# The chosen rows of the second batch: summed on TensorE instead of by scatter-add

## The edit

Scatter-add remains for the first batch (two tiles per expert). For the second batch VectorE builds, per tile, a matrix of 128 x 1024 in bfloat16 that holds a 1 where a row's token number equals the column's number. It splits the scaled float32 result into three bfloat16 parts (high, middle, low). TensorE multiplies each 128 x 128 block of the matrix with each part and accumulates over all experts in two PSUM banks: 8 token tiles x 2 row tiles x 3 parts = 48 matmuls per expert, each with a weight load. At the end VectorE adds x to the two banks and SyncE stores the second batch in two halves of 256 KB; the store of x ahead of the stage is for the first batch alone. The inner product has three PSUM banks instead of four, the transposes one instead of two, and the loops over experts are unrolled. GpSimd writes the column numbers once, in the routing stage.

```diff
+            pool.iota(r.numbers[:], pattern=[[1, S]], base=S, channel_multiplier=0,
+                      allow_small_or_imprecise_dtypes=True)
...
-            sp.dma_start(out.rearrange("b (t p) d -> p (b t) d", p=P), c.x[:]).then_inc(stored, 16)
+            sp.dma_start(out[0].rearrange("(t p) d -> p t d", p=P), c.x[:, 0:TPB, :]).then_inc(stored, 16)
...
     TILES = B * 2
+    OWN = 2
+    U_RING = 3
+    PARTS = 3
...
-        u_ps = [s.psum(f"u_ps{i}", [P, BANK]) for i in range(FC)]
-        xT_ps = [s.psum(f"xT_ps{i}", [P, BANK]) for i in range(2)]
+        u_ps = [s.psum(f"u_ps{i}", [P, BANK]) for i in range(U_RING)]
+        xT_ps = s.psum("xT_ps", [P, BANK])
         y_ps = [s.psum(f"y_ps{i}", [P, TILES, D]) for i in range(2)]
+        acc = [s.psum(f"acc{i}", [P, TPB // 2, D]) for i in range(2)]
...
+            for half in range(2):
+                t0 = half * TPB // 2
+                sp.wait_ge(summed, half + 1)
+                sp.dma_start(out[1].rearrange("(t p) d -> p t d", p=P)[:, t0:t0 + TPB // 2, :],
+                             sums[:, t0:t0 + TPB // 2, :]).then_inc(kept, 16)
...
-                for i in range(TILES):
+                for i in range(OWN):
                     pool.indirect_dma_start(out=out_rows, out_offset=index(e, i), in_=y_out[e % RING][:, i, :],
                                             in_offset=None, compute_op=ALU.add).then_inc(added, 16)
...
+            def combine(e):
+                pe.wait_ge(placed, e + 1)
+                pe.wait_ge(split_done, e + 1)
+                for t in range(TPB):
+                    for i in range(OWN):
+                        for part in range(PARTS):
+                            last = pe.matmul(acc[2 * t // TPB][:, t % (TPB // 2), :],
+                                             place[e % 2][:, i, t * P:(t + 1) * P], y_parts[e % 2][:, part, i, :],
+                                             start=False, stop=(e == NE - 1 and t % (TPB // 2) == TPB // 2 - 1
+                                                                and i == OWN - 1 and part == PARTS - 1))
...
+            for e in range(NE):
+                if e + 1 < NE:
+                    inner(e + 1)
+                if e + 2 < NE:
+                    turn(e + 2)
+                outer(e)
+                if e >= 1:
+                    combine(e - 1)
+            combine(NE - 1)
...
+            def find_places(e):
+                if e >= 2:
+                    dve.wait_ge(combined, e - 1)
+                for i in range(OWN):
+                    last = dve.tensor_scalar(place[e % 2][:, i, :], r.numbers[:], token_f[:, e, i:i + 1], None,
+                                             ALU.is_equal)
+                last.then_inc(placed, 1)
...
+                hi, mid, lo = (y_parts[e % 2][:, part] for part in range(PARTS))
+                link(dve.tensor_copy(hi, y_rest[:]))
+                link(dve.tensor_tensor(y_rest[:], y_rest[:], hi, ALU.subtract))
+                link(dve.tensor_copy(mid, y_rest[:]))
+                dve.tensor_tensor(lo, y_rest[:], mid, ALU.subtract).then_inc(split_done, 1)
+                dve.wait_ge(split_done, e + 1)
...
+            for e in range(NE):
+                find_places(e)
+                if e + 2 < NE:
+                    x_copy(e + 2)
+                y_copy(e)
+            for half in range(2):
+                t0 = half * TPB // 2
+                dve.wait_ge(combined, NE + half)
+                dve.tensor_tensor(sums[:, t0:t0 + TPB // 2, :], acc[half][:], c.x[:, TPB + t0:TPB + t0 + TPB // 2, :],
```

More of the change, by code:

```diff
@@ L1679, in __init__ @@
         self.staged = [s.sem(f"staged{i}") for i in range(RING)]
+        self.numbers = s.sbuf("token_numbers", [P, S], F16)
         self.slots = nc.dram_tensor("slots", [B, NE, TOPK], mybir.dt.uint32).ap()
@@ L1894, in chosen_experts @@
 def chosen_experts(core, c, ins, r, out):
-    LOOPS = NE // RING
     TILES = B * 2
-    out_rows = out.rearrange("b s d -> (b s) d")
+    OWN = 2
+    U_RING = 3
+    PARTS = 3
     with core.scope() as s:
@@ L1904, in chosen_experts @@
         w_up, w_down, staged = r.w_up, r.w_down, r.staged
-        y_out = [s.sbuf(f"y_out{i}", [P, TILES, D], F32) for i in range(RING)]
+        y_out = [s.sbuf(f"y_out{i}", [P, OWN, D], F32) for i in range(RING)]
+        y_rest = s.sbuf("y_rest", [P, OWN, D], F32)
+        y_parts = [s.sbuf(f"y_parts{i}", [P, PARTS, OWN, D], BF16) for i in range(2)]
+        place = [s.sbuf(f"place{i}", [P, OWN, S], BF16) for i in range(2)]
+        token_f = s.sbuf("token_f", [P, NE, OWN], F32)
+        zeros = s.sbuf("zeros", [P, BANK], BF16)
+        sums = s.sbuf("sums", [P, TPB, D], F32)
         xT = [s.sbuf(f"xT{i}", [P, BANK], F32) for i in range(2)]
         hidden = [s.sbuf(f"hidden{i}", [P, FC, BANK], F32) for i in range(2)]
-        u_ps = [s.psum(f"u_ps{i}", [P, BANK]) for i in range(FC)]
-        xT_ps = [s.psum(f"xT_ps{i}", [P, BANK]) for i in range(2)]
+        u_ps = [s.psum(f"u_ps{i}", [P, BANK]) for i in range(U_RING)]
+        xT_ps = s.psum("xT_ps", [P, BANK])
         y_ps = [s.psum(f"y_ps{i}", [P, TILES, D]) for i in range(2)]
+        acc = [s.psum(f"acc{i}", [P, TPB // 2, D]) for i in range(2)]
         gathered = [s.gpsimd_dma_sem(f"gathered{i}") for i in range(RING)]
         added = s.gpsimd_dma_sem("added")
-        x_turned, x_ready, upped, gelued, y_ready, y_copied, y_free = (
-            s.sem(n) for n in ("x_turned", "x_ready", "upped", "gelued", "y_ready", "y_copied", "y_free"))
+        (x_turned, x_ready, upped, gelued, y_ready, y_copied, y_scaled, split, split_done, placed, combined, cleared,
+         summed, kept) = (
+            s.sem(n) for n in ("x_turned", "x_ready", "upped", "gelued", "y_ready", "y_copied", "y_scaled", "split",
+                               "split_done", "placed", "combined", "cleared", "summed", "kept"))
         block = s.block()
@@ L1918, in _ @@
         def _(sp):
[L1919 to L1922, removed]
+            for e in range(RING, NE):
+                sp.wait_ge(y_ready, e - RING + 1)
+                load_expert(sp, ins, r, e, e % RING)
+            for half in range(2):
[3 more added lines that the diff above has]
+                             sums[:, t0:t0 + TPB // 2, :]).then_inc(kept, 16)
+            sp.wait_ge(kept, 32)
         @block.gpsimd
         def _(pool):
+            out_rows = out.rearrange("b s d -> (b s) d")
             def index(e, i):
@@ L1930, in gather @@
                 if e >= RING:
-                    pool.wait_ge(y_copied, e - RING + 1 + 2)
+                    pool.wait_ge(y_copied, e - RING + 1)
                 for i in range(TILES):
@@ L1940, in _ @@
                     gather(e + RING - 1)
-                pool.wait_ge(y_copied, e + 1 + 2)
+                pool.wait_ge(y_scaled, e + 1)
                 if e >= 1:
-                    pool.wait_ge(added, 16 * TILES * e)
-                    pool.sem_inc(y_free, 1)
-                for i in range(TILES):
+                    pool.wait_ge(added, 16 * OWN * e)
+                for i in range(OWN):
                     pool.indirect_dma_start(out=out_rows, out_offset=index(e, i), in_=y_out[e % RING][:, i, :],
@@ L1947, in _ @@
                                             in_offset=None, compute_op=ALU.add).then_inc(added, 16)
-            pool.wait_ge(added, 16 * TILES * NE)
+            pool.wait_ge(added, 16 * OWN * NE)
         @block.tensor
         def _(pe):
-            def turn(it, k):
-                e = RING * it + k
-                pe.wait_ge(gathered[k % RING], (it + k // RING + 1) * (16 * TILES))
-                pe.wait_ge(x_ready, e + 1)
-                for i in range(TILES):
-                    last = pe.transpose(xT_ps[k % 2][:, i * P:(i + 1) * P], rows[k % RING][:, i, 0:D], c.identf[:])
-                last.then_inc(x_turned, 1)
@@ L1960, in inner, with turn @@
[L1960 to L1963, removed]
+            def turn(e):
+                pe.wait_ge(gathered[e % RING], (e // RING + 1) * (16 * TILES))
+                if e >= 1:
+                    pe.wait_ge(x_ready, e)
+                for i in range(TILES):
+                    last = pe.transpose(xT_ps[:, i * P:(i + 1) * P], rows[e % RING][:, i, 0:D], c.identf[:])
+                last.then_inc(x_turned, 1)
@@ L1964, in inner @@
+            def inner(e):
+                pe.wait_ge(staged[e % RING], (e // RING + 1) * 32)
+                pe.wait_ge(x_ready, e + 1)
                 for f in range(FC):
-                    pe.wait_ge(gelued, FC * e + f + 1)
-                    pe.matmul(u_ps[f][:], w_up[k % RING][:, f * P:(f + 1) * P], xT[k % 2][:],
+                    n = FC * e + f
+                    if n >= U_RING:
+                        pe.wait_ge(gelued, n - U_RING + 1)
+                    pe.matmul(u_ps[n % U_RING][:], w_up[e % RING][:, f * P:(f + 1) * P], xT[e % 2][:],
@@ L1967, in inner, with outer @@
                               start=True, stop=True).then_inc(upped, 1)
```

(71 more changed lines are left out.)

## The program it belongs to

```python
scores = jnp.einsum('ntd,ed->nte', x, gate_w)
probs = jax.nn.softmax(scores, axis=-1)
g, m = jax.lax.top_k(probs.transpose(0, 2, 1), k)          # k = 256
xin = x[batch_idx, m]
h = jnp.einsum('nekd,edf->nekf', xin, w1)
h = jax.nn.gelu(h, approximate=False)
h = jnp.einsum('nekf,efd->nekd', h, w2)
out_tok = g[..., None] * h
out = jnp.zeros((n, t, d), dtype=x.dtype).at[batch_idx, m].add(out_tok)
return out
...
x = x + gb * _L1_ffn_ref(h, L1_ffn_gate_w, L1_ffn_w1, L1_ffn_w2)
```

## Where the time went without the edit

| what | value |
|---|---|
| time, median of 3 runs | 1380.58 us (1376.88 to 1382.67) |
| the profiled execution's own time | 1377.07 us |
| its span | 1375.3 us |
| PE busy | 1102.9 us (80%), 8841 instructions |
| DVE busy | 834.7 us (61%) |
| ACT busy | 689.9 us (50%) |
| POOL busy | 316.3 us (23%), 319 instructions |
| mean granted TensorE clock | 0.917 |
| last stage | first gather at 1255.8 us, last scatter-add issued until 1367.2 us |

### One profiled run, no edit

The page is one execution under the profiler, slowest core; times in us unless marked ns, Lnnn a source line. Parts: engine busy times, 40 slices in busy tenths (PEclk is TensorE's granted clock), DMA queues, the critical chain, the costliest instruction groups (busy, mean ns, idle before and its releaser), DMA issues. The chain is left out here.

```text
span 1375.3 us, 26507 instructions
## 1 busy us (share of the span) xinstructions
PE 1102.9 (80%) x8841; PEld 697.6 (51%) x8841; DVE 834.7 (61%) x1720; ACT 689.9 (50%) x1578; POOL 316.3 (23%) x319
## 2 busy tenths in 40 slices
PE   5868999999895999999958798588888887512872
PEld 3435666777443666777636687432333322401552
DVE  6965777777495777777733233688888870462110
ACT  2885666666286666666622112336777776301310
POOL 2860000000285000000014001481211112005675
PEclk9988999999998999999987999799999999555996
DMA  4003223220002123222012795122200000311432
GB/s 145 1 24 100 62 63 96 88 61 0 1 1 76 47 69 105 75 61 61 0 27 70 213 275 167 33 32 37 28 1 2 1 2 2 97 33 25 86 55 24
DMA packets 80451, 80.68 MB, mean 59 GB/s; under 512 B 10177, under 2 KB 63345, under 8 KB 80241
## 3 DMA queue, kind: packets, MB, share of 16 engines
q1 hardware_dynamic: 70256, 71.61, 18.5%
q0 software_dynamic: 6656, 6.43, 2.9%
q10 hardware_dynamic: 3456, 1.57, 0.4%
HBM read 34.22 MB, written 8.47 MB: 31 GB/s over the span
## 5 line engine op out<-in xcount | busy, mean ns | idle before, releaser
L609 DVE TENSOR_REDUCE negmax<-score 128x1 f32<-128x128 f32 (+7 forms) x256 | 193.9, 758 | 134.9 <-PE score L555 133.1
L642 ACT ACTIVATE prob<-score,negmax 128x128 f32<-128x128 f32 (+7 forms) x256 | 191.0, 746 | 68.0 <-DVE negmax L609 65.5
L1551 ACT ACTIVATE PT<-st 128x512 f32<-128x512 f32 (+3 forms) x384 | 162.9, 500 | 63.1 <-PE st L1453 61.7
L552 PE MATMUL score<-Ks,Qs 128*128 128x512 f16 (+3 forms) x768 | 172.4, 335 | 25.3 <-DMA Vs<-V 21.4
L397 POOL TENSOR_TENSOR turned<-by_cos,by_sin 128x256 f32<-128x256 f32 x128 | 112.9, 902 | 304.9 <-DVE by_sin L372 302.7
L582 PE MATMUL ctx_ps<-probT,Vs 128*64 128x128 f32 x2304 | 178.4, 283 | 0.0
L566 PE MATMUL probT_ps<-identf,prob 128*128 128x128 f32 x1152 | 171.3, 276 | 0.0
L1602 DVE TENSOR_REDUCE parts<-mx 128x2 f32<-128x1024 f32 (+3 forms) x160 | 137.4, 900 | 25.0 <-PE mx L1434 24.0
L598 ACT COPY probT<-probT_ps 128x128 f32<-128x128 f32 (+2 forms) x192 | 81.6, 425 | 125.3 <-PE probT_ps L566 125.3
L582 PEld LDWEIGHTS ctx_ps<-probT,Vs 128*64 128x64 f32 x2304 | 120.9, 136 | 39.1 <-issue 37.2
L566 PEld LDWEIGHTS probT_ps<-identf,prob 128*128 128x128 f32 x1152 | 124.0, 141 | 14.5 <-issue 2.1
(11 more groups left out here) (269 smaller groups left out, 1735.3 us busy)
## 6 DMA issues: line engine op xcount, KB each, us to landing
w_up<-L_ffn_W SPq DMA_DIRECT2D x48, 256.0 KB, 3.3
Qs<-Qp SPq DMA_DIRECT2D x16, 512.0 KB, 3.2
Qs<-Qp SPq DMA_DIRECT2D x32, 256.0 KB, 4.8
Ks<-Kp SPq DMA_DIRECT2D x16, 512.0 KB, 5.3
Vs<-V SPq DMA_DIRECT2D x16, 512.0 KB, 5.9
w_down<-L_ffn_W SPq DMA_DIRECT2D x24, 256.0 KB, 3.8
w_up<-L_ffn_w SPq DMA_DIRECT2D x8, 256.0 KB, 3.8
w_down<-L_ffn_w SPq DMA_DIRECT2D x8, 256.0 KB, 4.2
```

The costliest lines, as they stand in the source:

```text
L552: pe.matmul(out[:, k0:k1], Qs[a][:, order, h, i * P:(i + 1) * P], Ks[a][:, h if k_heads > 1 else 0, k0:k1], start=(order == 0), stop=(orde ...
L609: dve.tensor_reduce(negmax[:, n % 4:n % 4 + 1], score[n % 2][:, 0:width[p]], AX_X, ALU.max, negate=True).then_inc(maxed, 1)
L642: act.activation(prob[n % 2][:, 0:width[p]], score[n % 2][:, 0:width[p]], ACT.Exp, bias=negmax[:, n % 4:n % 4 + 1], accum_out=total[:, p % ...
L1551: act.activation(PT[e % RINGS][:, r, 0:width], st[n % RINGS][:, 0:width], ACT.Exp)\
```

## Forecast, written ahead of the run

GpSimd set the last stage's end; TensorE would take over. From 1279.0 us, TensorE's products, transposes and combines reach 1352; about 2 us and 8 us more give 1362 instead of 1375.3. Predicted 1367 us, from 1357 to 1379.

## Timing with the edit

The edit saved 1.5% of the run time.

The changed kernel took 1357.85 us (median of 4 runs, 1357.57 to 1365.7) against 1380.76 us before on the same chip: a ratio of 0.9845, with a 95% interval of 0.9819 to 0.9871. It is faster by 18 to 25 us. Timed a second time on another chip it took 1361.71 us against 1380.58 us (0.9871, 0.9825 to 0.9918).

A forecast was written before the change was run, and what follows sets the result against it.

The forecast's parts named there:

- That GpSimd set the end before, and that TensorE would take over: Last stage: GpSimd, about 12.5 us per expert, falls to 8.7; TensorE, about 10.7 us per expert, then bounds it.
- That the 48 extra matmuls per expert would take 2.9 us at full clock: TensorE, last stage: 0.118 us per matmul at clock 0.50, estimated half, 0.06 us, at full clock; 2.9 us per expert.
- That VectorE's extra work would fit beside that: VectorE, last stage: one-hot compares and splitting estimated at 4 us more per expert, fitting beside TensorE's and GpSimd's work.
- The way to the slower side: Last stage: clock 0.50 or 0.12 us per matmul makes combines 46 us instead of 23, end near 1390; slower outcome 0.11.
- The sum: From the first outer product's end near 1279.0, TensorE's work to 1352, then about 2 and 8 us: 1362 instead of 1375.3.
- The path from the first outer product to the finished sum: Last stage: inner products 21.6, outer 26, transposes 2.5, combines 23 us, then about 2 us for split and adding x.
- The split of the last expert: VectorE at the kernel's end: this split and the addition of x together cost about 2 us after TensorE's work.
- The second term, the time after that: Kernel's end: last store and closing take about the 8 us that the scatter-add's tail took.

## Looking back

### Why the prediction was right, and where its size was off

The main cause of the gain is that half of the scatter-adds left GpSimd, which had set the pace and the end of the last stage. Before, GpSimd spent about 12.6 us per expert on four gathers and four scatter-adds, and its last scatter-add was issued 18.5 us after TensorE's last matmul (until 1367.17 against 1348.72 us). In the changed kernel the last scatter-add is issued until 1347.77, before TensorE's end at 1349.17. With two more scatter-adds per expert put back, into an array that nothing reads, and everything else of the change kept (one more store ahead of the stage fills that array), the kernel took 1381.82 us, a ratio to the kernel before of 1.0017 (0.9998 to 1.0035): this shows that the gain is that of the scatter-adds taken away, and that the unrolled loops and other buffers brought nothing that can be measured while GpSimd sets the end.

- That GpSimd set the end before, and that TensorE would take over: right. TensorE needs 10.18 us per expert, against 10.7 predicted, and GpSimd 9.0 us where it goes without pause, against 8.7. Without any scatter-add TensorE's part of the stage stayed at 92.4 us from the first gather; with the one-hot products doubled it grew by 20.4 us and the whole kernel by 18.0 us. TensorE sets the pace of the changed stage. The very end is still GpSimd's: the drain with which it closes behind its last scatter-add took 3.98 us and ended at 1354.3, 1.9 us after SyncE, which waits for the store of the sums, was done.
- That the 48 extra matmuls per expert would take 2.9 us at full clock, by halving a measured 0.118 us at half clock: right, 2.68 us, or 56 ns each.
- That VectorE's extra work would fit beside that: right; it was put at 4 us per expert and is about 2.4 us (0.9 for two compares, 1.5 for the splitting), and TensorE waits for it once, 0.21 us.
- The way to the slower side, a clock of 0.50 in much of the stage or 0.12 us per matmul, for 1390 us: neither came. In the changed kernel the granted clock was 1.00 (2.4 GHz) from 1270 to 1340 us, with TensorE busy all of the time from 1280 on; before, it had fallen to 0.66 between 1290 and 1300 and to 0.83 between 1320 and 1340, where TensorE had waited 3 to 5 us for gathers. The price of this rival, 23 us, counted the combines alone; a lower clock would have slowed the other products too (in the kernel before an inner product took 5.96 us in a stretch with a granted clock of 0.56, against 3.60 at 1.00).
- The sum was 6 us too long: 1362 us for the span, against 1355.8. Two terms were mis-sized. The path from the first outer product to the finished sum was put at 75 us (73 of TensorE, 2 of VectorE's split and the addition of x) and took 70.8 (1279.07 to 1349.89 us). The prediction added up the durations of groups, which overlap their neighbours: an inner product of 3.60 us is followed 3.49 us after its start, an outer one of 3.74 after 3.57; and a combine, put at 2.9 us, is followed after 2.68. The split of the last expert ran beside the combine of the one before, so that only the addition, 0.7 us, was left of the 2 us.
- The second term, the time after that, was put at the 8 us of the scatter-adds' tail and was 5.9 us. That tail did not shrink (8.0 us from the end of the last scatter-add's issue to the end of the span, 8.1 before); the prediction added it behind TensorE's end, while it follows GpSimd's. Two paths run side by side: the finished sum at 1349.89 us needs about 3.9 us more for the store and the closing, as measured without any scatter-add, which would be 1353.8; the last scatter-add, issued until 1347.77, needs 8.0 and ends later, at 1355.8. That the sum came so near owes something to luck, since the path that it added up is not the one that ended last.
- The predicted time, 1367 us, is 9 us above the measured 1357.85, which lies less than 1 us inside the lower end of the range (1357 to 1379): 6 us are the two terms. The prediction does not say how 1362 us of span became 1367; 13 us less than the median of 1380.58 would be that. The other 3 us lie in the runs: the profiled execution before was at 1377.07 us, below its median of 1380.76. The pair of profiles gives 19.5 us of gain, the two timings 22.9 and 18.9.

What is left for the same step is small: with a third of the one-hot products TensorE ended 8.3 us sooner, but the stage got only 6.1 us shorter, since the scatter-adds that are left set its end.

### What to carry to other kernels

Where one engine issues many indirect transfers, count its time per item and compare when it and the computing engine finish: here 18.5 us lay between them, and they could be won by giving half of the scatter-adds to TensorE as one-hot products, though it was busy for 5 to 10 of every 10 us. Add up matmuls from start to start, not by their durations. After such a move look for the next limit at once: two engines that end within 2 us of each other (here 1352.4 and 1354.3 us, with what they do after their last counted instruction) leave little to win from either alone. And look at what lies between the last counted instruction and the end of the span: in the changed kernel the profile's chain of waits ran through TensorE and VectorE and stopped 5.9 us ahead of it, while GpSimd ended last.

### What the runs showed of the hardware

- 48 matmuls of 128x128 in bfloat16, each with its own weight load, followed each other every 56 ns at full clock, also in a row of 96 (0.056 us from start to start). The Trainium skill, TensorE: Matmul & The Clock Gate, in the section Back-to-back issue gap, gives about 81 ns for a sustained stream of such pairs and about 56 ns for an isolated one without its load. By 81 ns the eight combines would have been about 9.7 us longer, by an estimate from that page; this trace does not agree, and the measurement decides.
- VectorE compares 1024 16-bit numbers with one number per partition in 0.44 us where two such compares run undisturbed (0.88 us for both; 0.51 us in the mean of all 16), while a subtraction of 256 float32 elements from as many takes 0.43 us. The Trainium skill, VectorE: DVE Perf Modes, in the section Mode 4×_2P — both tricks at once, states that an operation with one 16-bit tensor source handles four elements a cycle, and one with two tensor sources can't; the trace agrees in so far as four times as many elements took the same time. The subtraction also has float32 operands, so these rows do not part the effect of the type from that of the second tensor.
- A scatter-add of 128 rows of 512 bytes occupies GpSimd for 1.57 us in the mean before and 1.62 after (1.55 to 1.84 us), and a gather of 128 rows for 0.96 us in both, with 0.30 us to the next. Putting back 16 scatter-adds made the stage 22.7 us longer, 1.4 us for each, and their landing is added where one has to wait for another: 2.5 to 3.0 us per expert at the end.
- The drain with which GpSimd closes took 5.28 us in the two kernels with four scatter-adds per expert and 3.98 us in those with two. In the kernel before and in the changed one it ended last.
- The code ahead of the stage, the same in all variants but for one store, ended up to 5.7 us apart (first gather at 1256.8 to 1262.5 us). A difference of a few microseconds at the end of a long kernel is better read from the stage.
